# Cross-attention with routed experts: x and the attention output turned by transposing transfers, k spread by GpSimd, v ahead of q

**Profile.** One profiled execution on the slowest core, in us unless ns is written; L12 is line 12 of the kernel. 1 busy time (PEld: TensorE's weight loads), 2 busy tenths in 40 slices (PEclk: granted clock), 3 DMA queues, 4 the chain that ended last, 5 costly groups with the idle time before them and its releaser, 6 DMA issues.

```text
span 2986.7 us, 70771 instructions
## 1 busy us (share of the span) xinstructions
PE 2853.7 (96%) x25794; PEld 2183.7 (73%) x25794; DVE 2056.2 (69%) x5399; ACT 1707.8 (57%) x4291; POOL 1464.5 (49%) x1867
## 2 busy tenths in 40 slices
PE   5889999999999999959999999999999999999998
PEld 3678888888888888737676767767676776767676
DVE  4568888888888888755656666565656656565664
ACT  3568888888888888734444444444444444444443
POOL 2356666666666666634243443434343343434333
PEclk8889999999999999979999999999999999999999
DMA  8974334333333333345444544545454454444442
GB/s 282 299 229 104 103 104 104 101 97 99 98 97 94 93 93 96 81 96 107 84 95 93 94 98 83 110 80 96 93 99 97 80 109 81 99 92 97 96 83 28
DMA packets 499391, 318.28 MB, mean 107 GB/s; under 512 B 337494, under 2 KB 438136, under 8 KB 499044
## 3 DMA queue, kind: packets, MB, share of 16 engines
q1 hardware_dynamic: 419092, 202.88, 27.6%
q0 software_dynamic: 57856, 67.12, 13.7%
q10 hardware_dynamic: 22096, 43.75, 4.1%
HBM read 122.24 MB, written 134.74 MB: 86 GB/s over the span
## 4 chain that ended last, share of the span: by engine, by line
PE 80%; DVE 6%; ACT 4%; DMA 4%; SPq 3%; issue 3%; POOL 1%; ACTq 0%; POOLq 0%; DVEq 0%
PE ps_s L722 9%; PE ps_s L723 9%; PE ps_s L724 9%; PE ps_t L724 6%; PE ps_t L722 6%; PE ps_t L723 6%; PE ps_s L753 5%; PE ps_s L749 4%; PE ps_v L780 4%; ACT sb_ex L555 3%; PE ps_t L765 3%; DVE sb_mn L985 3%; PE ps_v L724 3%; PE ps_v L722 3%; PE ps_v L723 3%
## 5 line engine op out<-in xcount | busy, mean ns | idle before, releaser
L674 ACT ACTIVATE sb_g<-ps_s,sb_b1e 128x512 f32<-128x512 f32 (+1 forms) x768 | 458.3, 601 | 360.5 <-PE ps_s L724 355.6
L523 POOL TENSOR_TENSOR sb_spare<-sb_spare 1x1 f32<-1x1 f32 x320 | 177.7, 555 | 977.2 <-ACT sb_y L684 976.5
L555 ACT ACTIVATE sb_ex<-ps_s,sb_mn 128x77 f32<-128x77 f32 x2048 | 467.5, 340 | 195.3 <-DVE sb_mn L985 193.1
L722 PE MATMUL ps_s<-sb_xT,sb_w_hi 128*128 128x512 f16 (+1 forms) x1536 | 519.8, 338 | 26.1 <-DMA sb_xT<-slot_table 15.6
L524 POOL DMA_INDIRECT out_x<-sb_y,sb_toki x320 | 500.6, 1564 | 59.6 <-issue 59.6
L723 PE MATMUL ps_s<-sb_xT,sb_w_hi 128*128 128x512 f16 (+1 forms) x1536 | 518.1, 337 | 0.0
L724 PE MATMUL ps_s<-sb_xT,sb_w_lo 128*128 128x512 f16 (+1 forms) x1536 | 518.0, 337 | 0.0
L684 ACT ACTIVATE sb_y<-sb_z,sb_eww 128x256 f32<-128x256 f32 x320 | 162.5, 508 | 589.9 <-DVE sb_z L1208 589.9
L1197 DVE TENSOR_TENSOR sb_h_lo<-sb_g,sb_h_hi 128x512 f16<-128x512 f32 (+1 forms) x768 | 450.3, 586 | 26.4
L443 POOL TENSOR_TENSOR sb_pg<-sb_ex,sb_gp 128x616 f32<-128x616 f32 x256 | 355.1, 1387 | 175.3 <-ACT sb_ex L555 169.9
L722 PE MATMUL ps_t<-sb_w_hi,sb_h_hi 128*128 128x256 f16 x1536 | 418.8, 273 | 0.0
(11 more groups left out here) (170 smaller groups left out, 6534.6 us busy)
## 6 DMA issues: line engine op xcount, KB each, us to landing
slot_table<-sb_h_lo ACTq DMA_DIRECT2D x20, 2072.0 KB, 9.0
sb_w1st<-in_w SPq DMA_DIRECT2D x32, 1024.0 KB, 5.6
sb_w2st<-in_w SPq DMA_DIRECT2D x32, 1024.0 KB, 5.8
sb_xin<-in_x SPq DMA_DIRECT2D x64, 256.0 KB
sb_res<-in_x SPq DMA_DIRECT2D x64, 256.0 KB
out_x<-sb_x SPq DMA_DIRECT2D x64, 256.0 KB, 3.2
sb_kblk<-sb_kc SPq DMA_DIRECT2D x512, 9.6 KB, 1.9
out_x<-sb_y,sb_toki POOLq DMA_INDIRECT x320, 3.8
```

Source lines behind the costliest of these rows:

```text
L555: ins = act.activation(ex[:, j % 2, SK * h:SK * h + SK], ps_s[:, h // HB, SK * (h % HB):SK * (h % HB) + SK], ACT.Exp, bias=mn[:, j % 2, h: ...
L674: act.activation(g32[:, f % 2, 0:n], up_bank(f)[:, 0:n], ACT.Gelu, bias=b1e[:, par, f:f + 1], scale=1.0 / WS).then_inc(gelu_done, 1)
L722: pe.matmul(o, a_hi, b_hi, start=first, stop=False)
```

**Starting point.**

- median of 3 runs: 2987.5 us (2987.43 to 2989.12)
- profiled execution: 2988.47 us, span 2986.7 us
- busy over the span: PE 96%, DVE 69%, ACT 57%, POOL 49%
- from 450 to 900 us (attention): PE 441.0 us, DVE 380.2, ACT 367.5, POOL 310.7; granted clock 1.00; DMA share 0.38
- from 1300 to 3000 us (experts): PE 1657.6 us, granted clock 0.99
- from 600 to 953 us: 19 steps of the attention stage

**Reference program.**

```python
# x (64, 256, 256), ctx (64, 77, 256), group_prob (64, 256, 77), all float32; 16 heads of 16
def attn(query, key_in, value, group_prob, mask):
    q, k, v = split_heads(query @ wq + bq), split_heads(key_in @ wk + bk), split_heads(value @ wv + bv)
    logits = einsum('bhqd,bhkd->bhqk', q, k) / sqrt(dh) + (1 - mask) * -1e9
    p = softmax(logits) * group_prob
    return merge_heads(einsum('bhqk,bhkd->bhqd', p, v)) @ wo + bo

x = x + attn(layernorm(x), ctx, ctx, group_prob, mask)
x = x + moe(layernorm(x))    # 32 experts, top 2, capacity 1229 rows, gelu(xe @ w1 + b1) @ w2 + b2
```

**Modification.** Normalised x is split into float16 high and low parts in SBUF (`xn16`), and two transposing transfers a step turn it; the attention output likewise (`att16`, `aT`). TensorE's transposes of both go. The block-diagonal k is formed by GpSimd, a product of k, broadcast over eight heads, with a mask of heads, in two instructions a step; the transfers for it and the memset of `kblk` go. On TensorE the v products move ahead of the scores of the fourth unit, and the q products behind them and behind the counts. The q products read both token halves by a strided view. ScalarE takes the high part of x just ahead of the second unit's exponentials, and the high part of q behind the routing's exponentials and xn2, ahead of the row's high part and the last exponentials. VectorE takes the low parts of q and of the row behind the counts' products.

```diff
@@ SyncE
                 if s.exists():
-                    sp.wait_ge(k_lo_done, s.n + 1)
...
-                    for h in range(HC):
-                        sp.dma_start(kblk[DH * h:DH * h + DH, s.par, :, :, SK * (h % HB):SK * (h % HB) + SK],
-                                     kc[DH * h:DH * h + DH, :, :, :]).then_inc(k_spread[s.par], 16)
+                    sp.wait_ge(xn_lo_done, s.n + 1)
+                    if after(s.n):
+                        sp.wait_ge(q_done, s.n)
+                    for t in range(TT):
+                        sp.dma_start_transpose(out=xnT[:, t, :, :], in_=xn16[:, t, :]).then_inc(xnT_turned, 16)
...
+                c = s.back(2)
+                if c.exists():
+                    sp.wait_ge(att_lo_done, c.n + 1)
...
+                    for t in range(TT):
+                        sp.dma_start_transpose(out=aT[:, t, :, :], in_=att16[:, t, :]).then_inc(aT_turned, 16)
@@ GpSimd
+            def spread_k(a, c):
...
+                pool.wait_ge(k_lo_done, a.n + 1)
+                if after(UNITS * (a.n - 1)):
+                    pool.wait_ge(s_done, UNITS * (a.n - 1))
+                pool.tensor_tensor(kblk[:, a.par, c, :, :].rearrange("p m (h k) -> p m h k", h=HB), bcast(kc[:, c, :, :], 2, HB),
+                                   bcast(bcast(cst[:, C_HEAD:C_HEAD + HB], 1, 2), 3, SK), ALU.mult).then_inc(kblk_done, 1)
...
                 group_probs(b, 1)
+                spread_k(a, 0)
...
                 group_probs(b, 2)
+                spread_k(a, 1)
@@ ScalarE
-                if c.exists():
-                    act.wait_ge(aT_done, c.n + 1)
...
-                    act.activation(aT_hi[:, :, :, :].rearrange("p t c q -> p (t c q)"), ps_b[:, :], ACT.Copy).then_inc(aT_hi_done, 1)
...
+                if a.exists():
+                    act.wait_ge(xn_done, a.n + 1)
+                    if after(a.n):
+                        act.wait_ge(xnT_turned, 16 * TT * a.n)
+                    act.activation(xn16[:, :, 0:D], xn[:, :, :], ACT.Copy).then_inc(xn_hi_done, 1)
                 if b.exists():
                     exp_unit(b, 1)
...
-                if a.exists():
-                    act.wait_ge(xnT_done, a.n + 1)
...
-                    act.activation(xnT_hi[:, :, :].rearrange("p c s -> p (c s)"), ps_b[:, :], ACT.Copy).then_inc(xnT_hi_done, 1)
                 probs_copy(b, 0)
                 if b.exists():
                     exp_unit(b, 2)
...
+                if o.exists():
+                    act.wait_ge(norm_done, UNITS * (o.n + 1))
...
+                    act.activation(att16[:, :, 0:D], att[:, o.par, :, :], ACT.Copy).then_inc(att_hi_done, 1)
+                probs_copy(b, 1)
...
                 if a.exists():
                     act.wait_ge(q_done, a.n + 1)
...
                     act.activation(q_hi[:, a.par, :, :].rearrange("p c s -> p (c s)"), ps_b[:, :], ACT.Copy,
                                    scale=1.0 / WS).then_inc(q_hi_done, 1)
...
@@ TensorE
-                    for k in range(DC):
-                        for t in range(TT):
-                            ins = pe.transpose(ps_b[:, S * k + P * t:S * k + P * t + P], xn[:, t, P * k:P * k + P], ident)
-                    ins.then_inc(xnT_done, 1)
...
                 probs_T(b, 1)
                 if b.exists():
                     scores(b, 3)
...
+                if a.exists():
+                    pe.wait_ge(xnT_turned, 16 * TT * (a.n + 1))
+                    if d.exists():
+                        pe.wait_ge(lg_done, d.n + 1)
+                    for m in range(DC):
+                        for k in range(DC):
+                            three(ps_b[:, S * m:S * m + S].rearrange("p (t s) -> p t s", t=TT), w_hi[:, 0, k, P * m:P * m + P], w_lo[:, 0, k, P * m:P * m + P],
+                                  xnT[:, :, k, :], xnT[:, :, 2 + k, :], k == 0, False)
...
+                    ins.then_inc(q_done, 1)
+                probs_v(b, 0)
...
@@ VectorE
-                if c.exists():
-                    dve.wait_ge(aT_hi_done, c.n + 1)
...
+                if a.exists():
+                    dve.wait_ge(xn_hi_done, a.n + 1)
+                    dve.tensor_tensor(xn16[:, :, D:2 * D], xn[:, :, :], xn16[:, :, 0:D], ALU.subtract).then_inc(xn_lo_done, 1)
                 normalise(b, -2)
...
                 sums(b, 2)
                 inverses(b, 2)
+                if o.exists():
+                    dve.wait_ge(att_hi_done, o.n + 1)
+                    dve.tensor_tensor(att16[:, :, D:2 * D], att[:, o.par, :, :], att16[:, :, 0:D], ALU.subtract).then_inc(att_lo_done, 1)
                 if b.exists():
                     least(b, 3)
...
```

More of the change, by code:

```diff
@@ L68 @@
 C_ONE = C_FILL + 2 * NST // 2
-C_END = C_ONE + P
+C_HEAD = C_ONE + P
+C_END = C_HEAD + HB
 def constants():
@@ L92, in constants @@
     c[[0, 32], C_ONE:C_ONE + P] = 1.0
+    c[:, C_HEAD:C_HEAD + HB] = (p[:, None] // DH) % HB == np.arange(HB)[None, :]
     return c
@@ L171, in moe_kernel @@
         xn = sb("xn", [P, TT, D])
-        xnT_hi = sb("xnT_hi", [P, DC, S], F16)
-        xnT_lo = sb("xnT_lo", [P, DC, S], F16)
+        xn16 = sb("xn16", [P, TT, 2 * D], F16)
+        xnT = sb("xnT", [P, TT, 4, P], F16)
         cT_hi = sb("cT_hi", [P, DC, 3, SK], F16)
@@ L187, in moe_kernel @@
         att = sb("att", [P, 2, TT, D])
-        aT_hi = sb("aT_hi", [P, TT, DC, P], F16)
-        aT_lo = sb("aT_lo", [P, TT, DC, P], F16)
+        att16 = sb("att16", [P, TT, 2 * D], F16)
+        aT = sb("aT", [P, TT, 4, P], F16)
         res = sb("res", [P, 2, TT, D])
@@ L248, in moe_kernel @@
         res_loaded = [sem(f"res_loaded{i}") for i in range(2)]
-        k_spread = [sem(f"k_spread{i}") for i in range(2)]
+        kblk_done = sem("kblk_done")
         x1_stored = [sem(f"x1_stored{i}") for i in range(2)]
@@ L255, in moe_kernel @@
         ctxT_done, cT_hi_done, cT_lo_done = sem("ctxT_done"), sem("cT_hi_done"), sem("cT_lo_done")
-        xnT_done, xnT_hi_done, xnT_lo_done = sem("xnT_done"), sem("xnT_hi_done"), sem("xnT_lo_done")
+        xn_hi_done, xn_lo_done, xnT_turned = sem("xn_hi_done"), sem("xn_lo_done"), sem("xnT_turned")
         k_done, k_hi_done, k_lo_done = sem("k_done"), sem("k_hi_done"), sem("k_lo_done")
@@ L263, in moe_kernel @@
         pv_done, norm_done = sem("pv_done"), sem("norm_done")
-        aT_done, aT_hi_done, aT_lo_done = sem("aT_done"), sem("aT_hi_done"), sem("aT_lo_done")
+        att_hi_done, att_lo_done, aT_turned = sem("att_hi_done"), sem("att_lo_done"), sem("aT_turned")
         proj_done, x1_done = sem("proj_done"), sem("x1_done")
@@ L362, in one_step @@
                 if s.exists():
-                    sp.wait_ge(k_lo_done, s.n + 1)
-                    if after(UNITS * (s.n - 1)):
-                        sp.wait_ge(s_done, UNITS * (s.n - 1))
-                    for h in range(HC):
-                        sp.dma_start(kblk[DH * h:DH * h + DH, s.par, :, :, SK * (h % HB):SK * (h % HB) + SK],
-                                     kc[DH * h:DH * h + DH, :, :, :]).then_inc(k_spread[s.par], 16)
+                    sp.wait_ge(xn_lo_done, s.n + 1)
[3 more added lines that the diff above has]
+                        sp.dma_start_transpose(out=xnT[:, t, :, :], in_=xn16[:, t, :]).then_inc(xnT_turned, 16)
                 c = s.back(2)
@@ L377, in one_step @@
                     sp.dma_start(o_d[c.n], x1[:, c.par, :, :]).then_inc(x1_stored[c.par], 16)
+                c = s.back(2)
+                if c.exists():
+                    sp.wait_ge(att_lo_done, c.n + 1)
+                    if after(c.n):
+                        sp.wait_ge(proj_done, c.n)
+                    for t in range(TT):
+                        sp.dma_start_transpose(out=aT[:, t, :, :], in_=att16[:, t, :]).then_inc(aT_turned, 16)
                 c = s.back(3)
@@ L428, in _ @@
             pool.memset(eps[:, :], EPS).then_inc(zeroed, 1)
-            pool.wait_ge(zeroed, 3)
+            pool.wait_ge(zeroed, 2)
             last_row = pool.to_reg(E * ROWS - 1)
@@ L453, in scatter @@
                         bounds_check=last_row, oob_is_err=False).then_inc(scattered[e.par], 16)
+            def spread_k(a, c):
+                if not a.exists():
+                    return
+                pool.wait_ge(k_lo_done, a.n + 1)
[3 more added lines that the diff above has]
+                                   bcast(bcast(cst[:, C_HEAD:C_HEAD + HB], 1, 2), 3, SK), ALU.mult).then_inc(kblk_done, 1)
             def one_step(s):
@@ L587, in one_step @@
                 a, b, c, d, o = s, s.back(1), s.back(3), s.back(4), s.back(2)
-                if c.exists():
-                    act.wait_ge(aT_done, c.n + 1)
-                    if after(c.n):
-                        act.wait_ge(proj_done, c.n)
-                    act.activation(aT_hi[:, :, :, :].rearrange("p t c q -> p (t c q)"), ps_b[:, :], ACT.Copy).then_inc(aT_hi_done, 1)
                 probs_copy(b, -2)
@@ L609, in one_step @@
                     if after(a.n):
-                        act.wait_ge(xnT_done, a.n)
```

(79 more changed lines are left out.)

16 lines of the change are left out of this document (removed).

**Predicted.** TensorE looked like the bound at 98%, but the loop through ScalarE's exponentials was taken to set the gaps: +0.9 and +0.5 us, +1.4 us a step, +87 us. Forecast 3072 us, between 2955 and 3130.

**After the run.** Slower: a run takes 4.5% more time than it did.

The changed kernel takes 3122.2 us (median of 4 runs, 3119.5 to 3124.8) against 2987.5 us before: slower by a ratio of 1.0451, interval 1.0433 to 1.0469, or +134.8 us. The experts start later by 131.3 us, so the loss lies in the attention stage.

A forecast was written before the change was run, and what follows sets the result against it.

The forecast's parts named there:

- the loop scores, minimum, exponentials: Attention step: scores wait for this loop four times a step; between second and third unit TensorE's work hides nothing.
- the eight transposes taken from TensorE: Four of xn, four of the attention output: about 1.25 us a step off TensorE, saving nothing in the two gaps.
- the gap behind the fourth unit: Fourth unit's scores to the next step's: later q and two high parts on ScalarE add 0.9 us with handovers.
- that behind the second: Gap between second and third unit: x's high part ahead of the second unit's exponentials adds 0.5 us.
- the two high parts: q's and the row's high part, 0.63 us each, must both pass ScalarE before the last exponentials.
- The end of q: Behind the fourth unit's scores: q products start after the counts, which end at 706.3; q is ready at 707.9.
- the spread: GpSimd forming block-diagonal k: two instructions of 1232 elements, 2.8 us each, making GpSimd 18.3 us of a step of 20.
- a condition: GpSimd is nearly full; if its spreads are slower than 2.8 us each, GpSimd sets the step.
- several us of slack before their readers: SyncE's four added transposing transfers a step were expected to land several us before they are read.
- The strongest way to the other side: ScalarE's queue slips so TensorE stays the bound; 1.25 us a step gained, about 2910 us; faster given 0.20.
- the 0.63 us: TensorE time per step of one group of four transposes, here those of the attention output.

**Why the prediction was right, and which terms were off.**

**The bound.** The prediction said that TensorE's 98% hide a second limit of the same size, the loop scores, minimum, exponentials, and that it is met where TensorE's work hides nothing, between the second and the third unit. This was right. From 300 to 1250 us TensorE's busy share fell from 98% to 88%, and the kernel got slower by 4.5%, 3122.2 us against 2987.5; no step got shorter by the eight transposes taken from TensorE.

**The main cause.** It is what the change does with x. With x turned by TensorE again, and q, v and the row's parts in their old places, but k by GpSimd and the attention output by transfers as changed, the kernel took 2998.3 us (one run), 124 us less than the 3122.2 us of the whole change. The largest part is a longer loop. The q products now run behind the fourth unit's scores, and q's high part (0.60 us) and the row's high part (0.62 us) must both pass ScalarE before the last exponentials can start; the high part of x (0.62 us) goes in ahead of the second unit's exponentials. The step grew from 18.43 to 19.40 us at full clock, 54 us over the 56 steps behind the first seven. With the row's high part cut to a thirty-second of its elements, 0.41 us less, the step was 18.99 and the kernel took 3074.9 us; with x's cut in the same way the step was 19.03 and the time 3098.7 us. Both stand in the loop with nearly their whole length.

**The size of the loop's terms.** The prediction summed +0.9 us for the gap behind the fourth unit and +0.5 us for that behind the second, 1.4 us in all. (Over 64 steps that is 90 us, where it wrote 87, and its 3072 us lie 84.5 us above the time before.) The timelines show 0.60 and 0.39. The step that missed is the one that gave the two high parts 0.63 us each on ScalarE. By the timeline they do take 0.60 and 0.62 us, but start closer together: q's at 755.70, the row's at 756.20, the exponentials at 756.72, so 0.50 and 0.52 us apart. The exponentials so start 4.06 us behind the start of the fourth unit's scores (752.66), where the prediction gives 4.30 (709.15 less 704.85, the start of those scores in the timeline before). The end of q was well placed: 3.01 us behind the scores, against 3.05. The term for the two gaps was put at nearly one and a half times what it is.

**The term that was missing.** A clock that falls was in no sentence of the prediction. From 300 to 1250 us the granted clock was 1.00 before and 0.96 after; it falls to the lower level, 1.2 GHz, behind waits of 1.40 us ahead of the first unit's scores, and a step in which it does takes about 21.1 us, or 22.5 to 22.9, in place of 19.4. With 19 matmuls a step that nothing reads put in the two idle times, the clock was granted in full and the kernel took 3075.6 us, 46.6 less. The Trainium skill, TensorE: Matmul & The Clock Gate, section What's actually happening, says that the clock is set by how busy TensorE has been; by that rule idle time can be charged twice, and the run with these matmuls agrees.

**The sum of the loss.** The 134.8 us are about, by the starts of q's high part, one a step: 25 up to the end of the first seven steps (the first start 12.3 us later, these steps 189.8 us against 176.9), 104 in the other 56 steps, and 6 behind them. Of the 104, 54 are the longer loop, 45 the clock, and 4 waits of other kinds. So the forecast of 3072 us lay 50 us under the time measured, inside its range but by errors of opposite sign: the loop's loss was put at 87 us where 54 were paid, and the clock's 45 and the 25 of the first steps were left out. That the number fell into the range is in part luck.

**GpSimd.** The prediction put the spread at 2.8 us an instruction, from 1232 elements against 616 in 1.39 us, and GpSimd at 18.3 us of a step. The spread took 1.2 to 1.7 us, and its row shows 616 elements: it goes over four heads and not eight, so the count was twice too high. This had no effect on the sum, in which GpSimd stood only as a condition. With the spread alone added to the kernel before, the step stayed at 18.43 us and the time fell to 2962.3 us in one run, 24 less than before, as the first 250 us lost TensorE's waits for the small transfers (31.3 us).

**The transfers.** The prediction gave the transposing transfers several us of slack before their readers. This held for x's from 300 us on, where they land 2.4 us after issue at the median, and it failed at two places. In the first 260 us, while the slot table is filled (a DMA share of 0.89 from 60 to 160 us), they land after 9.5 us, and TensorE waits for them 8 times, 49.6 us, where before it waited 31.3 us for the transfers of k. Here the 25 us of the first steps were lost: the seventh step after the first high part of q ended at 227.2 us, against 202.0 before and 198.5 with x turned by TensorE again and the rest changed. And the kernel with k by GpSimd and the attention output by transfers was slower by 36 us than with k by GpSimd alone. 24 of them are lost by the end of the first seven steps, where TensorE waits for the attention output's transfers; later it waits more often for the rows' transfers (27 times, 29.0 us, against 8 times, 9.9 us before). The rows' low part on VectorE ended 0.6 us later in the step, behind the low part of the attention output (1.27 us), just when SyncE's queue came free; which of the two costs how much is open. With the high parts of x and of the rows both cut the queue was free 0.65 us before the rows' low part was done, and there, in the step looked at, VectorE alone set the issue.

**The rival.** The strongest way to the other side was a TensorE that stays the bound, with 2910 us. It did not come: with the transposes of the attention output gone and x's part left as before, the step went from 18.43 to 18.17 us, so 0.26 of the 0.63 us were gained and not all. There TensorE waited for the exponentials too, 71 times, 35.5 us, against 5 times, 3.9 us before.

**What to carry to other kernels.**

Where an engine is busy for 98%, look for the gap in which its work ends just as a loop of other engines ends: an instruction put into such a loop costs nearly its full length (0.37 to 0.41 of 0.41 us here), and work taken off the busy engine brings little (0.26 of 0.63 us, or nothing). Before moving work off TensorE, ask whether what stays will leave it idle in every step, as the clock may then fall and charge the idle time again; a few matmuls that nothing reads tell by one run how much that is. And count the slack of what stands behind a new instruction in its queue, not only its own: the low part of the attention output was early enough in most steps, and delayed the rows' low part and so their transfers. Take the slack of a transfer also from the stretch in which the DMA engines are busiest: here it landed after 9.5 us at the median there and after 2.4 us later.

**What the runs showed of the hardware.**

VectorE's low part of the attention output took 1.27 us against 0.68 us for the same shape from x. It starts while GpSimd runs its product, and GpSimd's next instruction, the second spread, takes 1.67 us where the first takes 1.21. The timeline of the changed kernel:

```profile
708.48 1.21 POOL L469 TENSOR_TENSOR sb_kblk<-sb_kc,sb_cst 128x616 f16<-128x616 f16 x1
...
711.42 1.38 POOL L450 TENSOR_TENSOR sb_pg<-sb_ex,sb_gp 128x616 f32<-128x616 f32 x1
...
712.07 1.28 DVE L1126 TENSOR_TENSOR sb_att<-sb_att 128x512 f16<-128x512 f32 x1
...
712.76 1.67 POOL L469 TENSOR_TENSOR sb_kblk<-sb_kc,sb_cst 128x616 f16<-128x616 f16 x1
```

From the end of GpSimd's product (712.80) to that of VectorE's instruction (713.35) are 0.55 us, less than the 0.68 us of the whole work from x, so VectorE seems to have mostly stood still until then; no run separates the two. The Trainium skill, SBUF — State Buffer, section Who interferes with whom, says that a VectorE instruction with two SBUF inputs contends with a GpSimd instruction that reads SBUF, and that the order of issue decides which one blocks; this trace agrees in the main. Before the change the same split read one operand from PSUM and took 681 ns. It cost no time in this step: the fourth unit's minimum ends at 714.06, and its exponentials start at 715.43. With the high parts of x and of the rows both cut, the chain of waits passes through it.

The clock didn't fall at each long wait. In the changed kernel TensorE waited 1.40 us ahead of the first unit's scores in each of the 47 steps from 300 to 1250 us, and the clock fell 15 times. One such wait ended at 758.68 and was followed by no fall, and this one was:

```profile
717.40 0.44 PE L770 MATMUL ps_s<-sb_kblk,sb_q_hi 64*128 64x308 f16 x4 [1.40 <-ACT sb_ex L574]
```
